# Expert results added tile by tile into the output rows, weights split beside the attention batches, one program instead of two

**Profile.** How to read it: one execution, slowest core, us unless ns; L and a number is a source line. 1 busy time by engine, 2 the same in 40 slices (tenths; PEclk the granted TensorE clock), 3 DMA queues, 4 the chain that set the end, 5 groups by cost and what they waited for, 6 DMA issues and landing times. The chain is left out here.

```text
span 1801.0 us, 41077 instructions
## 1 busy us (share of the span) xinstructions
PE 1631.6 (91%) x12685; PEld 1437.5 (80%) x12686; DVE 1052.2 (58%) x2927; ACT 853.9 (47%) x2105; POOL 891.4 (49%) x1317
## 2 busy tenths in 40 slices
PE   5999999999999999999997539999999999999960
PEld 4998888788888888888875438888888888888850
DVE  4676686877968878678676653333333333333334
ACT  3776676676666666666664222222222222222210
POOL 3567566775876867758664433404040340405116
PEclk9999999999999999999998669999999999999985
DMA  4423132231231312313212132110220202003115
GB/s 142 135 61 69 49 68 53 63 76 42 77 69 55 82 54 66 75 43 83 57 47 76 59 123 97 59 67 28 96 99 28 96 28 99 26 26 102 50 39 160
DMA packets 102413, 127.16 MB, mean 71 GB/s; under 512 B 14416, under 2 KB 88576, under 8 KB 102272
## 3 DMA queue, kind: packets, MB, share of 16 engines
q1 hardware_dynamic: 89840, 86.06, 17.9%
q0 software_dynamic: 11856, 38.81, 6.4%
q10 hardware_dynamic: 576, 0.52, 0.1%
HBM read 92.31 MB, written 33.05 MB: 70 GB/s over the span
## 5 line engine op out<-in xcount | busy, mean ns | idle before, releaser
L761 ACT ACTIVATE pr<-rows,nmax 128x257 f32<-128x257 f32 x512 | 254.9, 500 | 107.2 <-DVE nmax L937 106.5
L372 POOL TENSOR_TENSOR ctxT_lo<-ctxT_all,ctxT_hi 128x512 fp32r<-128x512 f32 x128 | 165.8, 1295 | 254.3 <-ACT ctxT_hi L746 254.1
L92 PE MATMUL p<-w_hi,xT_hi 128*128 x568 | 235.4, 414 | 1.3 <-DVE xT_lo L1532 1.3
L92 PE MATMUL p<-w_hi,xT_lo 128*128 x568 | 224.4, 395 | 0.0
L92 PE MATMUL p<-w_lo,xT_hi 128*128 x568 | 223.3, 393 | 0.0
L1548 DVE TENSOR_TENSOR h<-g,p 128x512 f32<-128x512 f32 x142 | 97.7, 688 | 213.5 <-PE p L92 213.5
L937 DVE CUSTOM_DVE_ANT_0 rows<-psc,negbias_all 128x257 f32<-128x257 f32 x512 | 188.3, 423 | 41.2 <-PE psc L510 20.1
L1338 POOL CAST w_hi<-rows 128x2048 fp32r<-128x2048 f32 x21 | 39.0, 1898 | 345.6 <-PE py L92 336.4
L1536 DVE TENSOR_TENSOR hT_lo<-phT,hT_hi 128x512 fp32r<-128x512 f32 x142 | 98.2, 692 | 145.0 <-ACT hT_hi L1471 145.0
L1471 ACT CAST hT_hi<-phT 128x512 fp32r<-128x512 f32 x142 | 83.4, 587 | 203.5 <-PE phT L1402 193.9
L92 PE MATMUL pv<-wv_hi,ctxT_hi 128*128 128x256 f32 x512 | 161.1, 315 | 7.7 <-DVE nmax L937 7.7
(11 more groups left out here) (236 smaller groups left out, 4390.8 us busy)
## 6 DMA issues: line engine op xcount, KB each, us to landing
ctxT_all<-in_ctxT SPq DMA_DIRECT2D x128, 256.0 KB, 2.8
rows<-in_w POOLq DMA_DIRECT2D x21, 1024.0 KB, 8.5
ys_scratch<-zero_rows SPq DMA_DIRECT2D x32, 288.0 KB, 3.5
xt<-xs_scratch SPq DMA_DIRECT2D x71, 128.0 KB, 2.1
ys_scratch<-ysb SPq DMA_DIRECT2D x71, 128.0 KB, 1.7
rows<-stat_scratch SPq DMA_DIRECT2D x56, 128.0 KB, 5.0
out_x<-x_all SPq DMA_DIRECT2D x8, 512.0 KB, 3.3
x_all<-in_x SPq DMA_DIRECT2D x1, 3072.0 KB, 13.5
```

The source lines that it names most:

```text
L92: mm = pe.matmul(out, stationary[a], moving[b], start=(first and i == 0), stop=(last and i == len(EXACT) - 1))
L372: pool.tensor_tensor(ctxT[1][:, n % 2], raw[:, n % RING], ctxT[0][:, n % 2].bitcast(F32), ALU.subtract).then_inc(s_cl, 1)
L761: act.activation(pr[:, n % 2, g, :], sc[:, n % 2, g, :], ACT.Exp, bias=nmax[:, n % 2, g:g + 1], scale=-1.0, accum_out=rsum[:, n % 2, g:g + ...
```

**Old kernel.**

| | before |
|---|---|
| median of three runs | 1801.09 us |
| the profiled execution | 1802.83 us, span 1801.0 us |
| busy share: PE, DVE, ACT, GpSimd | 91%, 58%, 47%, 49% |
| DMA | 127.16 MB, mean 71 GB/s |
| last matmul of the attention stage ends | 1034.8 us |
| first expert matmul begins | 1062.98 us |
| last expert matmul ends | 1741.6 us |
| one expert tile, from one first matmul to the next | 9.49 us |

**Task.**

```python
x = x + xattn(layernorm(x), ctx, wq, wk, wv, wo, rel_bias)   # 16 heads, 257 keys
x = x + pooled_attention(layernorm(x), ...)                  # cumulative sums over the 32 tokens
# experts: each of the 4096 tokens goes to the 2 of 8 experts with the largest logits
n3 = layernorm(x)
logits = n3 @ gate_w
mult, sel = sparse_mixer_routing(logits)       # two gates, two experts for a token
w = sum(mult[:, :, None] * (sel[:, :, None] == arange(E)), axis=1)
h = silu(einsum('th,ehf->etf', n3, w1)) * einsum('th,ehf->etf', n3, w3)
x = x + einsum('etf,efh,te->th', h, w2, w)     # w1, w3: 256 x 1024; w2: 1024 x 256
```

**Change tried.**

- The two programs become one block; the barrier goes. Each engine runs its part of the first and then its part of the second.
- In three of every four batch steps a unit of 128x512 weights is loaded, its high part made on ScalarE, its low part on VectorE, and both stored to a new scratch in HBM (wsplit): 96 units, 48 MB written and 24 MB read. The clearing of ys goes.
- In the expert stage GpSimd issues loads of split weights, 1.5 MB in each of the first four tiles of an expert (or all 6 MB at once, for an expert with fewer than four), by tables of conditions. It splits nothing.
- The scattered rows grow from 256 to 265 values: the token's number and its eight gates ride along. x after the second part is stored to the output by SP during the batches.
- For each expert tile GpSimd gathers the 128 output rows of its tokens; VectorE adds the weighed tile to them as it leaves PSUM; GpSimd scatters them back. A tile's gather waits for the scatter of the tile before it.
- ys, the final gathers and the final adding are gone. More tables are made before the first tile.

```diff
+def units_at(n):
+    return [3 * ((n - 1) // 4) + (n - 1) % 4] if 0 < n <= B and (n - 1) % 4 < 3 else []
+
+def load_whole(pool, d, m, e):
+    for j in range(PARTS):
+        pool.dma_start(m["wbuf"][:, PARTS * (e % 2) + j, :], d["wsplit"][PARTS * e + j]).then_inc(m["s_wload"], 16)
...
 # attention stage, SP: units of weights, and x after the second part
+            def store_unit(w):
+                sp.wait_ge(s_ulo, w + 1)
+                at = 512 * (w % 12)
+                for part in range(2):
+                    row = PARTS * (w // 12) + PARTS // 2 * part + at // PCOLS
+                    sp.dma_start(d["wsplit"][row, :, at % PCOLS:at % PCOLS + 512], unit[part][:].bitcast(F32)).then_inc(s_ust, 16)
...
+                for c in due(n, K_BACK + 1):
+                    store_x2(c)
+                for w in units_at(n):
+                    store_unit(w)
+                    if w + 1 < UNITS:
+                        load_unit(w + 1)
 # GpSimd, attention stage
+                if n == B + K_SCALE:
+                    pool.wait_ge(s_attn, B)
+                    pool.wait_ge(s_rinv, B)
+                    pool.wait_ge(s_ust, 2 * 16 * UNITS)
+                    load_whole(pool, d, m, 0)
 # ScalarE and VectorE, attention stage; called in each step ahead of keep_prT(n)
+            def high_unit(w):
+                act.wait_ge(s_uraw, 16 * (w + 1))
+                after(act, s_ust, 2 * 16 * w)
+                act.copy(unit[0][:], unit_raw[:]).then_inc(s_uhi, 1)
...
+            def low_unit(w):
+                dve.wait_ge(s_uhi, w + 1)
+                dve.tensor_tensor(unit[1][:], unit_raw[:], unit[0][:].bitcast(F32), ALU.subtract).then_inc(s_ulo, 1)
 # expert stage, GpSimd: before, it split weights there and gathered at the end
-            for e in range(1, E):
-                pool.wait_ge(m["s_wload"], 48 * e)
...
-                for raw, (hi, lo) in split_weights(e):
-                    ins = pool.tensor_copy(hi, raw)
...
-            for i in range(TILES):
-                pool.indirect_dma_start(m["rows"][:, i, :], None, d["ys"],
-                                        bass.IndirectOffsetOnAxis(yslot_i[:, 0, i:i + 1], 0)).then_inc(s_earlier, 16)
-            pool.wait_ge(s_yready, 1)
...
+            def load_next(t):
+                pool.wait_ge(s_w2, NFH * t + 1)
+                alone(pool, m)
+                for n in ("part", "whole"):
+                    count = 1 if n == "part" else PARTS
+                    src, to = table(n + "_src", t, PARTS * E - count), table(n + "_dst", t, 2 * PARTS - count)
+                    pool.dma_start(m["wbuf"][:, bass.ds(to, count), :], d["wsplit"][bass.ds(src, count)].rearrange("j p n -> p j n"),
+                                   cond=table(n + "_some", t, 1), bounds_check="skip_entire_dma").then_inc(m["s_wload"], 16)
+
+            def pair(J):
                 for u in range(2):
...
+                    pool.wait_ge(s_own, t + 1)
+                    after(pool, s_added, 16 * t)
                     alone(pool, m)
+                    pool.indirect_dma_start(ysb[:, u, :], None, d["out"], bass.IndirectOffsetOnAxis(owner[:, u, :], 0),
+                                            bounds_check=TOKENS - 1, oob_is_err=False).then_inc(s_base, 16)
+                    load_next(t)
+                    pool.wait_ge(s_yk, t + 1)
                     alone(pool, m)
+                    pool.indirect_dma_start(d["out"], bass.IndirectOffsetOnAxis(owner[:, u, :], 0), ysb[:, u, :], None,
+                                            bounds_check=TOKENS - 1, oob_is_err=False).then_inc(s_added, 16)
 # expert stage, TensorE, at the head of each tile
                     par = slot_of(u)
+                    need = pe.value_load(need_i[0:1, bass.ds(t, 1)], min_val=64, max_val=128 + 32 * ETILES)
+                    pe.wait_ge(m["s_wload"], need)
                     pe.wait_ge(s_xTk, t + 1)
                     up(t, u, 0, par)
 # expert stage, VectorE
             def keep_y(J, t, u):
                 dve.wait_ge(s_w2, NFH * t + NFH + 1)
-                after(dve, s_ys[u], 16 * J)
-                dve.tensor_copy(ysb[:, u, :], py[:, D * u:D * (u + 1)]).then_inc(s_yk, 1)
+                dve.wait_ge(s_base, 16 * (t + 1))
+                dve.scalar_tensor_tensor(out=ysb[:, u, :], in0=py[:, D * u:D * (u + 1)], scalar=share[:, u, :],
+                                         in1=ysb[:, u, :], op0=ALU.mult, op1=ALU.add).then_inc(s_yk, 1)
...
+            def pick_gate(J, t, u):
+                dve.wait_ge(s_xl[u], 16 * (J + 1))
+                after(dve, s_added, 16 * (t - 1))
+                alone(dve, m)
+                dve.tensor_tensor(weighed[:, u, :], xt[:, u, D + 1:ROW], turn_of[:, bass.ds(t, 1), :].squeeze(1),
+                                  ALU.mult).then_inc(s_picked, 1)
+                dve.tensor_copy(owner[:, u, :], xt[:, u, D:D + 1].bitcast(I32)).then_inc(s_own, 1)
+                dve.wait_ge(s_picked, t + 1)
+                dve.tensor_reduce(share[:, u, :], weighed[:, u, :], AX.X, ALU.add)
...
                     gated(t, 1)
                     keep_hT(t, 1)
+                    if is_tile(t + 1):
+                        pick_gate(J + u, t + 1, (u + 1) % 2)
             peeled(dve, PAIRS, pair, 1, 2)
             keep_y(PAIRS - 1, ETILES - 1, U_LAST)
-            dve.wait_ge(s_earlier, 16 * TILES)
...
-            peeled(dve, NGRP // 2, combine)
```

More of the change, by code:

```diff
@@ L55 @@
 STATS = KINDS * GROUPS
[L56 removed]
+UNITS = 12 * E
+WCOLS = CH * F
+PARTS = 4
+PCOLS = 2 * 3 * WCOLS // PARTS
 DELTAS = S + T - 1
@@ L180, in attend_and_route @@
         heads = sb("weighed_by_head", [P, CH, HPG, T])
+        unit_raw = sb("unit_raw", [P, 512])
+        unit = split("unit", [P, 512])
+        qxT = split("qxT", [P, CH, GTOK])
+        m["x"] = sb("x_all", [P, TILES, D])
+        xn = sb("xn", [P, GT, D])
+        z = xn
+        spread_flat = sb("stat_spread", [P, KINDS * CH * GTOK])
         attnT = sb("attnT_all", [P, 2, CH, GTOK])
@@ L903, in _ @@
                     route_exp(c)
+                for w in units_at(n):
+                    high_unit(w)
                 if n + 1 < B:
@@ L1128, in _ @@
             low_k(0)
+            dve.wait_ge(m["s_on"], 16)
+            dve.tensor_reduce(row_sum[:], m["const"][:, C_TRI:C_TRI + P], AX.X, ALU.add).then_inc(s_token, 1)
+            dve.wait_ge(s_token, 2)
+            dve.tensor_scalar(padrow[:, D:D + 1].bitcast(I32), row_sum[:], float(2 * TOKENS), None, ALU.add).then_inc(s_pad, 1)
+            dve.tensor_scalar(column[:], row_sum[:], -1.0, float(P - 1), ALU.mult, ALU.add).then_inc(s_token, 1)
+            dve.wait_ge(s_token, 3)
+            dve.scalar_tensor_tensor(out=token[:], in0=m["const"][:, C_TILE:C_TILE + TILES], scalar=float(P),
+                                     in1=column[:].broadcast_to([P, TILES]), op0=ALU.mult, op1=ALU.add).then_inc(s_token, 1)
+            dve.wait_ge(s_token, 4)
             dve.wait_ge(s_bias, 16 * T)
@@ L1190, in _, with expert_programs, weights @@
                     keep_ranks(c, banks(c, n))
+                for w in units_at(n):
+                    low_unit(w)
                 if n < B:
                     keep_prT(n)
-def experts(nc, d, m):
-    with ExitStack() as ctx:
+        return sync, gpsimd, tensor, scalar, vector
+def expert_programs(nc, d, m, ctx, sems):
+    if True:
         def sem(name):
-            return ctx.enter_context(nc.semaphore(name))
+            return sems.enter_context(nc.semaphore("ffn_" + name))
         def sb(name, shape, dt=F32):
             return ctx.enter_context(nc.sbuf_tensor(name, shape, dt))
[L1205 to L1225, removed]
+        split_w = sb("wbuf", [P, 2 * PARTS, PCOLS], F32R)
+        m["wbuf"] = split_w
+        wbuf = [split_w[:].rearrange("p (u s j) n -> p u s (j n)", u=2, s=2)[:, :, part] for part in range(2)]
+        def weights(k, chunks):
+            return [w[:, :, WCOLS * k:WCOLS * (k + 1)].rearrange("p u (c n) -> p u c n", c=chunks) for w in wbuf]
+        w1, w3, w2 = weights(0, CH), weights(1, CH), weights(2, FCH)
         xT = [sb(f"xT_{n}", [P, 2, CH, P], F32R) for n in ("hi", "lo")]
@@ L1230, in experts @@
         ysb = sb("ysb", [P, 2, D])
-        later = [t[:].rearrange("p n (i d) -> p (n i) d", d=D) for t in (g, h)]
-        gidx = sb("gidx", [P, 2, GT], I32)
+        xt = sb("xt", [P, 2, ROW])
+        owner, share, weighed = m["owner"], m["share"], m["weighed_gates"]
+        cnt_i, tl_i, ends_i = m["cnt_i"], m["tl_i"], m["ends_i"]
+        cntp, tl, ends = m["cntp"], m["tl"], m["ends"]
+        cmp, turn_of, ct = m["cmp"], m["expert_of_tile"], m["ct"]
+        te, tb, tr, tv, tn, more = [m[n] for n in ("te", "tb", "tr", "tv", "tn", "more")]
+        row_i, exp_i, par_i, need_i = [m[n] for n in ("row_i", "exp_i", "par_i", "need_i")]
         def bank(name):
@@ L1258, in is_tile, with pad_tails, sync, load @@
             return not isinstance(t, int) or t < ETILES
```

(124 more changed lines are left out.)

251 lines of the change are left out of this document (81 added, 170 removed).

**After the run.** Change in run time: +5.8%.

The changed kernel takes 1906.33 us (median of four runs, 1904.86 to 1908.04) against 1801.33 us for the kernel before in the same measurement: a ratio of 1.0584, with a 95% interval of 1.0565 to 1.0602. It is 105 us slower, where 43 us faster was forecast.

The account below looks back on a forecast made before the run. TensorE was taken to bound both long stages, with time removed at seam and tail outside them: 1801 - 54 (tail) - 10 (seam) + 7 (batches) + 14 (expert tiles) = 1758 us, range 1733 to 1808.

Parts of the forecast that it names:

- the strongest way to the other side: Expert tiles: GpSimd's queue strictly in order, weight tile's chain about 12.5 us, 28 tiles lose 3 each, say 1850; slower: 0.18.
- The tail: Behind the last matmul: 59.4 us of gathers and adding shrink to about 5 us, a gain of 54 us.
- the forecast 5 us: Behind the last matmul: one add (0.4 us), one scatter issue (0.96), its landing (2.5) and some waits remain.
- The seam: Last row scatter to first expert matmul: without barrier, weight split and slowed table step, gain about 10 us.
- The batches: Batch steps: a unit's 0.7 us of VectorE in three of four steps is mostly hidden; 7 us of cost allowed.
- The expert tiles: Expert stage: late scatters behind weight loads cost 1 us in 28 tiles, plus a little for TensorE's table read; 14 us.
- the mechanism that was forecast: Expert tiles: a scatter behind a weight load comes late, VectorE stands in its add, TensorE runs out of work; 1 us each.
- the forecast's 8.2 us for the chain: Each expert tile: scatter issue 1.0, landing 2.5, gather issue 1.0, landing 2.5, add 0.4, with waits, in a 9.49 us tile.

**Why the prediction was wrong.**

1758 us was forecast, with a range of 1733 to 1808, and 1906 was measured. That is also beyond the 1850 that was named as the strongest way to the other side. The removal of the tail came nearly as forecast; the two cost terms, 7 us among the batches and 14 us among the expert tiles, are the steps that failed, with 76.6 and 81.0 us.

**The main cause.** The change makes in-order engines wait, ahead of work that TensorE needs, for things that come late, and makes TensorE read a table at the head of each tile. Neither the sum of the added bytes nor that of the added arithmetic cost the time: with the units of weights taken in other steps of the batches and the first of them loaded earlier, and with TensorE waiting for an earlier count without a table read, the kernel moved the same 218.20 MB, did the same splitting and adding, and took 1788.0 us where the change as made took 1906.3. Those 118 us are more than the 105 us by which the change lost.

**What a wait costs.** It costs more than its length. Behind the waits the granted clock was 0.50 and 0.57 for 4 us each in the two looked at; over the two long stages it was 0.96 and 0.97 where it had been 0.99 and 1.00. Busy time times the missing share of the clock, an estimate from the trace in steps of 2 us, comes to 46 us in the changed kernel, 8 in the kernel before and 16 with the waits moved. So some 38 of the 158 us that the two stages lost are slower matmuls behind waits, and 31 of the 38 were gone with the waits. The forecast had no such term.

**The tail (54 us of gain forecast): right but for 4 us.** Behind the last matmul 59.4 us became 9.3, a gain of 50.1. What stays is longer than the forecast 5 us. GpSimd reads its tables once more and issues two skipped loads ahead of the last scatter, which it issues 1.7 us after the last add begins; and the span runs on for 6.5 us behind that issue, where a scatter lands in 2.5 us in the median. What fills the other 4 us isn't shown.

**The seam (10 us forecast): the term was too large, 3.8 us.** The barrier went and the table step of 4.95 us fell to 0.74, but the first tile's rows, asked for at 1125.3, were turned at 1134.0 as they lay behind 6 MB of the second expert's weights. With those weights asked for later, the first matmul came 4.6 us earlier relative to the issue of the rows, and the first adds waited 4.33 and 2.34 us for their gathers instead; the whole kernel took 1786.3 us against 1788.0 without that, no difference.

**The batches (7 us of cost forecast): the failing step.** It was argued that a unit's 0.7 us on VectorE is mostly hidden as VectorE is free 96 of 400 us. That much is true: over most steps with a unit the changed kernel keeps pace with the one before within 0.05 us. What the step left out is that ScalarE, in order, waits for the unit's load ahead of a copy that TensorE needs. The load is issued one step ahead, on the queue that carries 1 MB of spread statistics for each group of batches, and the DMA engines are full while these go (a share of 1.01 over 7 us). ScalarE stood 62.5 us in 16 waits for such loads, 11.9 of them at the first. Beside that, the low part took 2.40 us instead of 0.68 when it met a long product of GpSimd. The stage lost 76.6 us. With no unit in the step of the spreading, and the first load issued earlier, the kernel took 1863.9 us, 42 less; with none beside the long product either, 1840.2, another 24 less. A free share of VectorE says nothing about what an in-order engine stands behind.

**The expert tiles (14 us of cost forecast): the other failing step, 81 us, and its largest part was of another kind.** It was argued that a scatter behind a weight load comes late and costs 1 us in 28 tiles, with a little for TensorE's table read. From the first add to the last the kernel before takes 663.3 us and the changed one 743.7; the 80.4 us between them divide so:
- 37 us were a count (38 by the medians): at the first tile of six experts TensorE waited for a semaphore that included the skipped loads of the tile just before, the last of which GpSimd issued 4.4 us after TensorE was through with that tile, in the gap looked at. With TensorE waiting for a count two tiles older, the kernel took 1868.0 us; gaps of 16 to 18 us fell to 10. In the first of the gaps some 1.6 of the 6 us too many were slow matmuls behind the wait.
- 13.5 us were the read at the head of each tile, called a little (19 by the medians, with a scatter of 12 us in both kernels): without it the kernel took 1849.4 us. It lengthens the step from the last transposes of a tile to the first product of the next from 0.35 to 0.72 and 1.01 us by turns, and nothing hides it there, except where GpSimd's chain is longer still.
- 29.8 us are left without both. Here the mechanism that was forecast is at work, by the rows and not by a run without it: the cycle of gather, table reads, scatter and landing is 10.86 us in a tile with a weight load. The size was off twice: the forecast's 8.2 us for the chain left out GpSimd's table reads, which sit between gather and scatter, and the landing behind weights takes 3.5 us instead of 2.4. There are 24 such tiles and not 28, as the first two experts are loaded whole. In the changed kernel a part of this was covered by tiles of 10.0 us.

**The stated way to the other side** was a strictly ordered queue of GpSimd that makes weight tiles 12.5 us long and ends near 1850 us. The side was right and the reason was not the main one: the landing behind weights is 1.1 us longer, not the 4 that it needed, and the largest losses came from waits that it does not contain.

Open: even with the waits moved the kernel is 30 us above the 1758 forecast, as the expert tiles take 32 us and the batches 12 us more than in the kernel before; no run tells what holds up the batches there, nor what lengthens single tiles in the stretches of weight loads to 12.5 to 13.6 us, in one GpSimd stands 6.11 us ahead of its gather, 3.4 of them after the scatter has landed, in another its table reads take 3.55 us.

**What to carry to other kernels.**

Work that is slipped into an in-order engine's idle time cost next to nothing here by its duration and nearly everything by its waits: before it is put ahead of something urgent, look up what else is on the queue that feeds it in that very step, and issue its load more than one step ahead or leave such steps out. A wait on a count should name the event that is needed, not the newest one that happens to share the semaphore; skipped transfers are issued by somebody too. When a change both removes a tail and adds to steady stages, compare the kernels milestone by milestone: 50 us of real gain were hidden here under 158 us of waits, some 38 of them slower matmuls behind the waits.

**What the runs showed of the hardware.**

- A conditional load that is skipped still took GpSimd its table reads: 1.3 and 2.4 us ahead of the two loads of each tile, while the skipped issues themselves show as 0.04 us and the issued 1.5 MB load as 0.57.
- A table read on TensorE's sequencer right before a tile's first product cost 0.37 and 0.66 us by turns, though TensorE was busy with matmuls up to it.
- After 5.49 us in which TensorE stood, its granted clock was 0.50 over the next 4 us; after 4.71 us, 0.57. In the run where TensorE waited for the earlier count, where no such stand of 5 us is left among the expert tiles, the granted clock is 1.00 over all 707 us of them.
- 96 casts on ScalarE and 96 subtractions on VectorE, about 125 us of engine time (96 times 0.62 and 0.68), and 72 MB of extra traffic left the batches 9.8 us longer once none of them stood in a bad step (11.8 us in the run with the expert stage's waits moved too).
